# Value pair 0 between the two key/query rows, product 7 ahead of product 5, and an exact maximum for the key/query scale

### Which function is being tuned?

```python
hn = _group_norm(x, gamma, beta)                      # 32 groups
qkv = jnp.einsum('bchw,oc->bohw', hn, qkv_w) + qkv_b[None, :, None, None]
q, k, v = jnp.split(qkv, 3, axis=1)                   # each to (b, h*w, c)
...
scale = 1.0 / math.sqrt(c)
attn = jax.nn.softmax(jnp.einsum('bnc,bmc->bnm', q, k) * scale, axis=-1)
out = jnp.einsum('bnm,bmc->bnc', attn, v)
...
out = jnp.einsum('bchw,oc->bohw', out, proj_w) + proj_b[None, :, None, None]
return x + out
```

### What was edited?

From the second image on, all engines take the pieces of the front part in the order t row 0, u pair 0, t row 1, u pairs 1 to 3; the first image keeps its order. The low halves of row 1 move one pair later, and the first score pair waits for them product by product. In every group of seven, product 7 comes before product 5, and the addition that reads product 7 no longer waits for the fourth product but for the third. The key/query scale is taken from the exact largest absolute value (reduction, transpose, reduction, product with ones) where it was taken from a sum of squares. The power of two by which u is scaled is larger.

```diff
-    US = 2.0 ** -18
+    US = 2.0 ** -14
...
-    ORDER = (1, 6, 5, 7, 2, 4, 3)
+    ORDER = (1, 6, 7, 5, 2, 4, 3)
...
+    FRONT_0 = [("t", r) for r in range(TR)] + [("u", j) for j in range(UJ)]
+    FRONT = [("t", 0), ("u", 0), ("t", 1)] + [("u", j) for j in range(1, UJ)]
+    TABLES = []
+    for front in (FRONT_0, FRONT):
+        USES = []
+        for kind, i in front:
+            USES += [(kind, i, 1, kind + "_act", 2 * i + 2), (kind, i, 6, kind + "_dve", 5 * i + 1),
+                     (kind, i, 7, kind + "_dve", 5 * i + 2), (kind, i, 5, kind + "_dve", 5 * i + 5),
+                     (kind, i, 4, kind + "_dve", 5 * i + 4)]
+        for j in range(SJ):
+            USES += [("s", j, 1, "s_act", j + 1), ("s", j, 6, "s_dve", 6 * j + 1), ("s", j, 7, "s_dve", 6 * j + 2),
+                     ("s", j, 5, "s_dve", 6 * j + 6), ("s", j, 2, "s_dve", 6 * j + 4), ("s", j, 4, "s_dve", 6 * j + 5)]
+        for i in range(2 * CT):
+            USES += [("o", i, 0, "out", i + 1)]
+        TABLES.append((USES, {u[:3]: n for n, u in enumerate(USES)}))
     MB = 7
-    AT = {u[:3]: n for n, u in enumerate(USES)}
+
+    def table(b):
+        return TABLES[min(b[1], 1)]
+
+    def turn(b, *key):
+        return table(b)[1][key] % MB
...
             def one(b, last):
-                for r in range(TR):
-                    t_sums(b, r)
-                for j in range(UJ):
-                    u_low(b, j)
+                for kind, i in (FRONT_0 if b[1] == 0 else FRONT):
+                    if kind == "t":
+                        t_sums(b, i)
+                    else:
+                        u_low(b, i)
...
                 t_high(b, 0, 0)
-                t_first(b, 1)
-                t_high(b, 0, 1)
-                t_c11(b, 1)
+                if b[1] == 0:
+                    t_first(b, 1)
+                    t_high(b, 0, 1)
+                    t_c11(b, 1)
                 u_first(b, 0)
-                t_high(b, 1, 0)
+                if b[1] == 0:
+                    t_high(b, 1, 0)
                 u_c11(b, 0)
-                u_first(b, 1)
-                u_high(b, 0)
-                u_shift(b, 0)
+                if b[1] == 0:
+                    u_first(b, 1)
+                    u_high(b, 0)
+                    u_shift(b, 0)
+                else:
+                    t_first(b, 1)
+                    u_high(b, 0)
+                    u_shift(b, 0)
+                    t_high(b, 0, 1)
+                    t_c11(b, 1)
+                    u_first(b, 1)
+                    t_high(b, 1, 0)
                 u_c11(b, 1)
-                t_high(b, 1, 1)
                 u_first(b, 2)
                 u_high(b, 1)
                 u_shift(b, 1)
                 u_c11(b, 2)
+                t_high(b, 1, 1)
...
             def t_part(b, r, k):
-                pe_at = NP * r + (2, 4, 4, 6, 7)[k]
+                pe_at = NP * r + (2, 3, 4, 6, 7)[k]
...
-            v.tensor_tensor(amsq[:, :], amx[:, :], amx[:, :], ALU.mult).then_inc(am_ready, 1)
+            v.tensor_reduce(am[:, :], amx[:, :].rearrange("p (a b) -> p a b", b=CT), axis=AX.X, op=ALU.max,
+                            apply_absolute_value=True).then_inc(am_ready, 1)
+            dve.wait_ge(am_turned, 1)
+            link(v.tensor_reduce(amt[:, :], bank[1][0:3, 0:P], axis=AX.X, op=ALU.max))
+            v.tensor_scalar(amd[:, :], ident[0:3, 0:3], amt[:, 0:1], None, ALU.mult).then_inc(am_diag, 1)
             l11, l12, l21, l22 = (at32[:, 0:2, 0:CH], at32[:, 2:4, 0:CH], at32[:, 0:2, CH:C], at32[:, 2:4, CH:C])
             dve.wait_ge(am_full, 1)
-            link(v.tensor_reduce(asum[:, :], bank[1][:, 0:3 * CT].rearrange("p (a b) -> p a b", b=CT), axis=AX.X, op=ALU.add))
-            link(v.tensor_scalar(s1[:, 0:1], asum[:, 1:2], (1.0 / (C * XMAX)) ** 2, TINY, ALU.mult, ALU.max))
-            link(v.tensor_scalar(s0[:, 1:2], asum[:, 2:3], TINY, None, ALU.max))
-            link(v.tensor_tensor(s0[:, 0:1], asum[:, 0:1], s1[:, 0:1], ALU.max))
-            root_powers(slice(0, 2), s0[:, 0:2], W_TOP)
+            link(v.tensor_copy(amr[:, :], bank[1][:, P:P + 3]))
+            link(v.tensor_scalar(s1[:, 0:1], amr[:, 1:2], 1.0 / (C * XMAX), 1e-30, ALU.mult, ALU.max))
+            link(v.tensor_scalar(s0[:, 1:2], amr[:, 2:3], 1e-30, None, ALU.max))
+            link(v.tensor_tensor(s0[:, 0:1], amr[:, 0:1], s1[:, 0:1], ALU.max))
+            powers(slice(0, 2), s0[:, 0:2], W_TOP)
...
                 t_part(b, 0, 4)
-                t_low(b, 0, 0)
+                if first:
+                    t_low(b, 0, 0)
+                    for k in range(3):
+                        t_part(b, 1, k)
+                    b_low()
+                    for k in range(3, 5):
+                        t_part(b, 1, k)
+                    out_shift()
+                    t_low(b, 0, 1)
                 for k in range(3):
-                    t_part(b, 1, k)
-                if first:
-                    b_low()
-                t_part(b, 1, 3)
-                t_part(b, 1, 4)
-                if first:
-                    out_shift()
-                t_low(b, 0, 1)
-                for j in range(UJ):
+                    u_part(b, 0, k)
+                if not first:
+                    t_low(b, 0, 0)
+                u_part(b, 0, 3)
+                u_part(b, 0, 4)
+                if not first:
+                    for k in range(2):
+                        t_part(b, 1, k)
+                    t_low(b, 0, 1)
+                    for k in range(2, 5):
+                        t_part(b, 1, k)
+                for j in range(1, UJ):
                     for k in range(3):
                         u_part(b, j, k)
-                    if 1 <= j < 3:
+                    if first and j < 3:
                         t_low(b, 1, j - 1)
+                    if not first and j > 1:
+                        t_low(b, 1, j - 2)
                     u_part(b, j, 3)
                     u_part(b, j, 4)
...
             def s_pair(b, m):
                 w = slice(m * P, m * P + P)
                 for p in ORDER:
+                    if m == 0 and p in (1, 6):
+                        wait(pe, t_lo, 2 * TR, b, 2 * TR - (p == 1))
...
-            pe.wait_ge(am_ready, 1)
-            mm(bank[1][:, 0:3 * CT], ones[:, :], amsq[:, :], start=True, stop=True).then_inc(am_full, 1)
             pe.wait_ge(wv_in, 16)
             pe.wait_ge(wpt_read, CT)
             pe.wait_ge(at_read, CT)
             for t in range(CT):
                 for o in range(CT):
+                    if t == 0 and o == 1:
+                        pe.wait_ge(am_ready, 1)
+                        nc.tensor.transpose(bank[1][0:3, 0:P], am[:, :], ident[:, :]).then_inc(am_turned, 1)
+                    if t == 0 and o == 3:
+                        pe.wait_ge(am_diag, 1)
+                        mm(bank[1][:, P:P + 3], ones[0:3, :], amd[:, :], start=True, stop=True).then_inc(am_full, 1)
...
-                for r in range(TR):
-                    t_row(b, r)
-                    if first:
-                        out_shift(r)
-                for j in range(UJ):
-                    u_pair(b, j)
-                wait(pe, t_lo, 2 * TR, b, 2 * TR)
```

More of the change, by code:

```diff
@@ L45, in attention_block_kernel @@
            "s_act": SJ, "s_dve": 6 * SJ, "out": 2 * CT}
-    USES = []
-    for r in range(TR):
-        USES += [("t", r, 1, "t_act", 2 * r + 2), ("t", r, 6, "t_dve", 5 * r + 1), ("t", r, 5, "t_dve", 5 * r + 5),
-                 ("t", r, 7, "t_dve", 5 * r + 2), ("t", r, 4, "t_dve", 5 * r + 4)]
-    for j in range(UJ):
[L53 to L59, removed]
+    FRONT_0 = [("t", r) for r in range(TR)] + [("u", j) for j in range(UJ)]
[13 more added lines that the diff above has]
+        TABLES.append((USES, {u[:3]: n for n, u in enumerate(USES)}))
     MB = 7
-    AT = {u[:3]: n for n, u in enumerate(USES)}
+    def table(b):
+        return TABLES[min(b[1], 1)]
+    def turn(b, *key):
+        return table(b)[1][key] % MB
     x_d = x.rearrange("b (t p) h w -> b p t (h w)", p=P)
@@ L99, in attention_block_kernel @@
         amx = sb("amx", [P, 3 * CT])
-        amsq = sb("amsq", [P, 3 * CT])
+        am = sb("am", [P, 3])
+        amt = sb("amt", [3, 1])
+        amd = sb("amd", [3, 3])
+        amr = sb("amr", [P, 3])
         bsq = sb("bsq", [P, CT])
@@ L114, in attention_block_kernel @@
         prod1 = sb("prod1", [P, 1])
-        asum = sb("asum", [P, 3])
         bsum = sb("bsum", [P, 1])
@@ L194, in attention_block_kernel @@
         am_ready, am_full, bm_full = sem("am_ready"), sem("am_full"), sem("bm_full")
+        am_turned, am_diag = sem("am_turned"), sem("am_diag")
         bm_read = sem("bm_read")
@@ L391, in _, with bk @@
                 act.dma_start(vrow[at:at + rows.shape[0], :], rows).then_inc(vrow_in, 16)
-            def bk(kind, i, p):
-                return bank[AT[kind, i, p] % MB]
+            def bk(b, kind, i, p):
+                return bank[turn(b, kind, i, p)]
             def x_norm(bn, p):
```

(91 more changed lines are left out.)

### Where does the old version spend its time?

The page is one execution under the profiler, slowest core; times in us unless marked ns, Lnnn a source line. Parts: engine busy times, 40 slices in busy tenths (PEclk is TensorE's granted clock), DMA queues, the critical chain, the costliest instruction groups (busy, mean ns, idle before and its releaser), DMA issues.

```text
span 1907.6 us, 25698 instructions
## 1 busy us (share of the span) xinstructions
PE 1882.5 (99%) x9994; PEld 979.8 (51%) x9994; DVE 1253.6 (66%) x2396; ACT 902.3 (47%) x1194; POOL 623.1 (33%) x402
## 2 busy tenths in 40 slices
PE   8999999999999999999999999999999999999999
PEld 4645546454464644646455464544646446464454
DVE  7885756766666666765757667675666667657562
ACT  6562545535455353554625445354453535545251
POOL 3523234330343414334232343313434143341320
PEclk9999999999999999999999999999999999999999
DMA  4053260623516144160532606235061451615224
GB/s 177 23 115 107 45 171 6 145 77 67 155 23 156 44 75 147 30 163 29 104 118 45 163 15 144 78 66 156 18 153 52 69 152 24 165 34 90 88 45 110
DMA packets 350841, 173.66 MB, mean 91 GB/s; under 512 B 274920, under 2 KB 340480, under 8 KB 350720
## 3 DMA queue, kind: packets, MB, share of 16 engines
q1 hardware_dynamic: 350672, 172.02, 36.9%
q10 hardware_dynamic: 48, 0.01, 0.0%
HBM read 71.32 MB, written 33.55 MB: 55 GB/s over the span
## 4 chain that ended last, share of the span: by engine, by line
PE 87%; DVE 9%; issue 2%; ACT 1%; DMA 0%; DVEq 0%; ACTq 0%
PE bank L997 29%; PE bank L999 28%; PE bank L998 28%; DVE tmp L747 2%; DVE mid L787 2%; DVE mid L738 1%; ACT tmp L473 1%; DVE tmp L756 1%; PE bank L1133 1%; DVE tmp L753 1%; PE bank L1109 0%; DVE st L621 0%; DVE rinv L781 0%; DVE top L712 0%; DVE zmax L774 0%
## 5 line engine op out<-in xcount | busy, mean ns | idle before, releaser
L998 PE MATMUL bank<-ptl,uu 128*128 128x512 f16 x1024 | 388.1, 379 | 0.0
L999 PE MATMUL bank<-pth,uu 128*128 128x512 f16 x1024 | 388.1, 379 | 0.0
L997 PE MATMUL bank<-pth,uu 128*128 128x512 f16 x1024 | 388.1, 379 | 0.0
L997 PE MATMUL bank<-xh,top 128*128 128x512 f16 x896 | 339.8, 379 | 1.0
L999 PE MATMUL bank<-xh,top 128*128 128x512 f16 x896 | 339.6, 379 | 0.0
L998 PE MATMUL bank<-xl,top 128*128 128x512 f16 x896 | 339.6, 379 | 0.0
L342 POOL TENSOR_TENSOR top<-top 128x512 f32<-128x512 f32 x30 | 60.8, 2027 | 637.3 <-ACT top L402 637.3
L997 PE MATMUL bank<-bh,xh 128*128 128x257 f16 x896 | 245.0, 273 | 13.8 <-DVE mid L738 12.2
L999 PE MATMUL bank<-bh,xl 128*128 128x257 f16 x896 | 244.4, 273 | 0.0
L998 PE MATMUL bank<-bl,xh 128*128 128x257 f16 x896 | 244.1, 272 | 0.0
L787 DVE SCALAR_TENSOR_TENSOR mid<-tmp,rsc,mid 128x1024 f16<-128x1024 f32 x128 | 179.0, 1408 | 45.5 <-ACT mid L484 45.5
(11 more groups left out here) (174 smaller groups left out, 2714.5 us busy)
## 6 DMA issues: line engine op xcount, KB each, us to landing
ob<-in_x SPq DMA_DIRECT2D x128, 256.0 KB, 3.5
out<-ob SPq DMA_DIRECT2D x128, 256.0 KB, 3.2
xs<-in_x SPq DMA_DIRECT2D x15, 2048.0 KB, 9.0
pth<-in_L_conv_qkv_w SPq DMA_DIRECT2D x8, 256.0 KB, 5.4
xs<-in_x SPq DMA_DIRECT2D x4, 512.0 KB, 7.7
pth<-mid SPq DMA_TRANSPOSE x128, 3.3
ptl<-mid SPq DMA_TRANSPOSE x128, 3.3
ptl<-in_L_conv_proj_w SPq DMA_DIRECT2D x1, 1024.0 KB, 10.4
```

The source lines that it names most:

```text
L997: mm(dst, wh, mh, start=(start and k == 0), stop=False, skip_group_check=True)
L998: mm(dst, wh, ml, start=False, stop=False, skip_group_check=True)
L999: ins = mm(dst, wl, mh, start=False, stop=(stop and k == n - 1), skip_group_check=True)
```

### How fast was the old version?

| | |
|---|---|
| time, median of 3 runs | 1909.84 us (1909.62 to 1914.02) |
| profiled execution | 1909.41 us, span 1907.6 us |
| granted TensorE clock | 1.0 over the span |
| busy: TensorE matmul | 1882.5 us (99%) |
| busy: VectorE, ScalarE, GpSimd | 1253.6 us (66%), 902.3 us (47%), 623.1 us (33%) |
| chain that ended last, by engine | TensorE 87%, VectorE 9%, issue 2%, ScalarE 1% |

### What did the forecast say?

TensorE, busy 99% of the span, was taken to bound the kernel, the rest mattering only where its weight loads wait. Sum: 1909.8 - 19 + 11 + 3 - 7 + 1 = about 1899 us, range 1888 to 1908.

### Did it help?

Run time stayed within half a per cent, down by 0.49%.

The changed kernel takes 1900.85 us (1900.39 to 1904.81, six runs) against 1909.95 us in the same session: ratio 0.9951, 95% interval 0.994 to 0.9963, about 9 us less; the forecast was 1899 us, in a range of 1888 to 1908. The profiled execution has a span of 1899.0 us, 8.6 us less than before.

What follows compares the result with a forecast made beforehand.

Steps and rivals of the forecast that it cites:

- Both waits of the value stage go: Value stage: TensorE's weight loads stop waiting for VectorE before pairs 0 and 3, saving about 19 of 21.2 us.
- Row 1's third piece will stand behind the low half: Row 1 on VectorE: the piece waits behind row 0's second low half, losing 0.75 us in 15 images, 11 us.
- My own two times for it, 22.0 and 21.5: Row 1, after row 0 begins: third piece ends at 22.0 us, product 3 is ready for it at 21.5 us.
- Perhaps 3 us before the first score pair: Before the first score pair: it needs the last low half sooner, so perhaps 3 us more are lost.
- The order saves perhaps 7 us in the score stage: Score stage: VectorE adds one product earlier, saving it roughly half a microsecond per pair, perhaps 7 of 13.5 us.
- The longer maximum costs about 1 us: Setup: taking the exact maximum is longer and adds about 1 us.

### Why the total came out as predicted, and which steps did not

The time, 1900.85 us where 1899 was forecast, and its direction were right; the account behind it was right in part. The main cause is the product order, not the move of value pair 0. With product 7 ahead of product 5, VectorE can add it while TensorE works the next product. That order alone, put into the kernel before, took 11.5 us off (1899.75 against 1911.25 us), and with the same order but the addition held back to the fourth product the kernel took 1910.19 us, as before. On top of the order the rest of the change roughly cancels: beside the profile of the order alone, that of the changed kernel has its second image begin 4.6 us later, through the setup and the first image, and the images after the first together take 2.4 us less, through the move of pair 0.

- **Both waits of the value stage go, about 19 us, through the move of pair 0.** They go, but they are worth 15.7 us by the stage's length (1.05 us in 13 images, 1.40 in one and 0.65 in one), and the credit was wrong: of the 1.05 us the order alone takes 0.40, the wait of pair 3, and only the 0.65 us of pair 0 need the move. I had given the order no part in the value stage. With the old order put back, the moved pair left the kernel 18 us slower than before (1929.15 against 1911.25 us).
- **Row 1's third piece will stand behind the low half; 0.75 us, 11 us in all.** The mechanism was right: in the profile of the changed kernel the piece is done 21.8 us after row 0 begins, where I had put 22.0, and the loads wait 11.3 us in 15 places. But a load that waits 0.75 us costs 0.43, as an idle 0.12 us and a head start of 0.21 us are usual there: row 1 took 9.50 us and, with the third piece put ahead, 9.07. My own two times for it, 22.0 and 21.5, were 0.5 us apart and not 0.75. The term is 6.5 us.
- **Perhaps 3 us before the first score pair.** It showed in one image of 15 (0.7 us). The low half was in time in the others.
- **The order saves perhaps 7 us in the score stage.** Right in kind; it is 0.33 us in each of 14 images, with 0.15 us lost again in one of them, and nothing in the last: 4.5 us in all.
- **The longer maximum costs about 1 us.** Too small. The maximum alone, put into the kernel before, cost 3.6 us (1.3 to 5.9), since the first image's low halves stand behind that chain. In the profile of the changed kernel the first image ends 4.4 us later: it begins 2.6 us later, its t stage, part of which ran at a lower clock (last section), takes 1.3 us more, and its u stage 0.5 us more. The order of ScalarE's work in the first image, which I took as unchanged, is a part of that: with the sum of squares put back, that u stage still took 23.58 us, where the order alone has 21.86.

The sum by what was measured: -15.7 + 6.5 + 0.7 - 4.5 + 4.4 = -8.6 us, the difference of the two profiled spans (1907.6 and 1899.0 us); the medians differ by 9.1 us. Four of the five terms were too large and one was too small. That the total was met all the same, 9 us where the terms gave 11, is luck: the errors offset each other.

### What carries over to other kernels?

Where an engine that is only 66% busy makes the bottleneck wait, look at what stands in front of the late piece in that engine's program: here a long instruction ahead of a short one that somebody needs. Freeing one short piece a step earlier (here by swapping two products) can be worth more than moving whole blocks, and it decides whether the move pays at all. Price a wait by the gap between matmuls or by the length of the stage, not by the idle time of the weight load, and split a change of several parts before crediting any of them.

### What did the hardware show that I had not expected?

The cost of a waiting weight load depends on the matmuls around it: beside 512-column matmuls 0.75 us of waiting cost 0.43, beside 257-column ones 0.76 us cost 0.65. Two waits per image in the score stage of the kernel before, 13.5 us in all and also beside 512-column matmuls, cost 4.6 us.

VectorE and GpSimd lengthened each other's instructions, and in these traces the start decided which one paid. The second low half of row 1 on VectorE took 2.98 us in most images of the kernel before, where GpSimd's low half of u (1.13 us) had started 0.29 us ahead of it. With the product order alone it took 2.28 us, started 0.07 us ahead, and GpSimd's took 3.19 us. In the one image of the kernel before in which VectorE started first, the lengths were 2.28 and 3.19 us too. So 0.36 us of earlier work on VectorE became 1.06 us there, and with it went the wait of value pair 3. This is read from the traces; no run moved GpSimd's instruction alone.

The setup is not the same from one execution to the next. Stretches of the changed kernel, with TensorE, its weight loads, VectorE, ScalarE and GpSimd (busy time and count), then the granted clock, DMA share and GB/s:

```profile
42.00:46.00 4.00, 1.72 (x7) 0.51 (x6) 4.00 (x4) 1.77 (x6) 0.00 (x0) 1.00 0.00 0
46.00:50.00 4.00, 4.00 (x12) 1.50 (x11) 3.96 (x4) 3.40 (x8) 1.65 (x1) 0.57 0.00 0
```

After 2.3 us of idleness of TensorE before the first image the granted clock averaged 0.57 for 4 us, with 512-column matmuls up to 427 ns apart instead of 216, the lower of the two levels (1.2 and 2.4 GHz). Yet with the old order put back the same 2.3 us wait was followed by a clock of 1.00, and with the maximum alone the first 30 us ran at 0.94 instead. In that profile and in the one with row 1's third piece put ahead of the low half the first image began at 49.4 us, where the changed kernel began it at 45.0. So what brings the lower clock on here stays open; differences of a few microseconds in the first 50 us need several runs.
